# VectorE's visits in two edge stages of a four-layer graph network: from straight code to a loop on the engine, with more buffers

## The chip, the core and the metric

The kernel runs on one core of one Trainium2 chip. The metric is the device time of one execution in microseconds (us). The engines are TensorE (PE in the profile, its weight loads PEld), VectorE (DVE), ScalarE (ACT), GpSimd (POOL) and SyncE (SP). Each has a sequencer of its own, which carries out register arithmetic, branches and semaphore waits between the engine's instructions; the profile writes these under DVEq, PEldq and so on and does not count them as busy.

## The reference, cut to what matters

Four graph layers follow each other over 3125 nodes of 128 channels and 53125 edges (two directions of 25000 pairs, and one loop edge for each node), each added to its input and normalised. The edges come sorted by target (`dst`). Two of the four layers do work on each edge, and the change lies in these two:

```python
# second layer: an MLP on each edge
msg_in = jnp.concatenate([node_features[row], node_features[col], edge_features], axis=1)
h = jax.nn.relu(msg_in @ W1.T + b1)
messages = h @ W2.T + b2
agg = jax.ops.segment_sum(messages, col, num_segments=node_features.shape[0])

# fourth layer: a filter of each edge times the row of its neighbour
h = x @ W_in.T + b_in
Wij = shifted_softplus(f_ij @ W_f.T + b_f) * rcut_ij[:, None]
x_ij = h[idx_j] * Wij
agg = jax.ops.segment_sum(x_ij, idx_i, num_segments=n_atoms)
```

The first layer is a sum over neighbours by a dense adjacency matrix, the third a softmax-weighted sum over neighbours. Neither is touched.

## The kernel before, in words

`build` runs phases one after the other: prepare, adjacency, gin (first layer), layernorm, edge_mlp (second layer), layernorm, genconv (third layer) and interaction (fourth layer). The edge stage of edge_mlp is called stage A here, that of interaction stage B.

**Pairs and visits.** The 53125 edges are cut into 208 pairs (`PAIRS`) of two groups of 128 edges. The nodes are cut into tiles, of 64 (`MW`) in stage A and of 125 (`P`) in stage B. A visit is one pair with one tile that it has edges in: a pair that reaches over a tile border is visited once for each tile. So stage A has 256 visits and stage B 232. Which pair and which tile a visit has depends on the data. A table of words is therefore made on the chip, one word for each visit, with the pair's column in its lower nine bits and the tile above them. An engine that needs them loads eight words at a time into registers (`visits_of`), takes them apart (`column_of`, `slot_of`, `tile_of`) and uses the result as an address or as a value to wait for.

**Stage A, one visit.** SyncE loads `kmat` of the visit with two transfers (the pair's targets, spread over 64 rows, and the pair's edge attributes) into one of `KB` = 3 buffers, as soon as the product of three visits ago is done. VectorE turns the targets into a matrix of ones and zeros (`by_node`). TensorE multiplies (`products`). GpSimd gathers the rows of the neighbours of a pair from `p_rows` by two indirect transfers into one of `RING` = 4 slots of `gathered`. VectorE adds the rows to the product (`add`), ScalarE takes the ReLU, VectorE makes two more matrices of ones and zeros (`by_edge`), TensorE sums over each target (`total`), and VectorE adds this to the node sums `R` (`collect`). In each visit v VectorE's order is by_node(v+1), add(v), collect(v-1), by_edge(v+1).

**Stage B, one visit.** SyncE copies the edge attributes, TensorE transposes them (for two visits at once) and multiplies them with the filter's weights, ScalarE takes Abs, Exp and Ln. VectorE's order in visit v is softplus(v), hots(v) (the matrices of ones and zeros), message(v) (two instructions: filter times cutoff times gathered row) and collect(v-2). TensorE's `total` sums the message over its targets. Gathered rows have `SLOTS` = 8 slots of two groups each, the other buffers are `DEPTH` = 4 deep.

**What sets the order.** All five engines run straight code: each visit is written out by a Python loop at build time. Waits stand between the instructions as the code has them. GpSimd's gather of pair g waits until VectorE's add (stage A, `s_add`) or message (stage B, `s_msg`) has used pair g-RING (g-SLOTS), by a count that it loads from the table `done`. It tells VectorE by `s_gd` that pair g is there two pairs later (`LAG` = 2).

In the lines of the profile of before, VectorE's part of stage A is L1260 (by_node), L1268 (by_edge, its wait L1277 stands in add), L1273 and L1279 (add) and L1287 (collect); that of stage B is L2203 (hots), L2210 (softplus), L2215 to L2219 (message) and L2229 (collect). GpSimd's gathers are L1202 and L2134. TensorE's matmuls are L1369 and L1380 in stage A, L2333, L2341 and L2351 in stage B.

## Time and profile before

| | us |
|---|---|
| median of 3 runs | 2746.03 (2744.12 to 2757.14) |
| the profiled execution | 2766.33 |
| its span, from the first to the last instruction | 2764.6 |
| TensorE, VectorE, GpSimd busy | 1951.3, 1548.7, 1359.6 |
| stage A in the span | 624 to 1368 |
| stage B in the span | 2008 to 2712 |

The profiled execution's time holds its span and 1.7 us around it. A busy time is the sum of an engine's instructions. Idle time before an instruction is put down to what released it: another engine's instruction, a transfer (DMA), "remote" (a semaphore that more than one could have raised), or "issue", where the engine waited for nothing that the profile shows, which includes the time of its sequencer. PEclk is the TensorE clock that was granted, as a share of full speed.

### The profile page before, as it was taken

Reading aid. Unit: us, or ns where it says so; the run is one execution under the profiler, and the core shown is the slowest. Engines: PE = TensorE matmul, PEld = TensorE weight load, DVE = VectorE, ACT = ScalarE, POOL = GpSimd, SP = SyncE. Lnnn points to the kernel's source line nnn. Section 1 sums busy time; section 2 is a strip of 40 time slices with the busy share of each in tenths; the row PEclk is TensorE's granted clock in tenths of the full one; section 3 lists DMA queues with packets and bytes.
Section 4 is the critical chain, followed back from the end, with each engine's and each line's share of the span. In section 5 each row is a group of like instructions: output and inputs, shape, how many; then the busy total and the mean of one; then the engine's idle time right before and its main releaser. Section 6 shows DMA issues by size and latency. Waiting matters only on the chain. (4 is left out here: it accounts for less than half of the span.)

```text
span 2764.6 us, 42960 instructions
## 1 busy us (share of the span) xinstructions
PE 1951.3 (71%) x8321; PEld 1399.4 (51%) x8321; DVE 1548.7 (56%) x4666; ACT 912.2 (33%) x2111; POOL 1359.6 (49%) x1337
## 2 busy tenths in 40 slices
PE   4886787776666676666779989899845555555557
PEld 3664454455565565665654544445534344444445
DVE  7996911144454455554455666556645555565555
ACT  3994111111111111111135062450334444444443
POOL 0001277725554554554317758587165555555550
PEclk9997988875555555555579999999866666666667
DMA  0001011123232332332311111111311111111110
GB/s 10 0 0 37 1 19 18 17 66 81 79 84 78 82 88 78 88 86 76 89 30 18 19 12 17 15 18 19 127 51 46 45 47 50 47 49 48 47 47 32
DMA packets 195712, 128.60 MB, mean 47 GB/s; under 512 B 138368, under 2 KB 177985, under 8 KB 194614
## 3 DMA queue, kind: packets, MB, share of 16 engines
q0 software_dynamic: 40256, 60.21, 9.9%
q1 hardware_dynamic: 151415, 58.11, 8.5%
q10 hardware_dynamic: 3841, 8.16, 0.9%
q8 instruction: 59, 0.97, 0.1%
q14 instruction: 141, 1.16, 0.1%
HBM read 106.83 MB, written 13.34 MB: 43 GB/s over the span
## 5 line engine op out<-in xcount | busy, mean ns | idle before, releaser
L1202 POOL DMA_INDIRECT work<-p_rows,small x416 | 396.0, 952 | 345.1 <-DVE work L1279 214.8
L2134 POOL DMA_INDIRECT adj<-h_rows,adj x416 | 395.0, 950 | 339.7 <-DVE adj L2219 189.9
L2351 PE MATMUL ps<-adj 128*128 128x125 f32 x928 | 226.2, 387 | 310.7 <-DVE adj L2229 229.7
L1369 PE MATMUL ps<-work 128*128 x1024 | 303.7, 452 | 138.5 <-DVE work L1260 91.9
L2351 PEld LDWEIGHTS ps<-adj 128*128 128x128 f32 x928 | 196.0, 283 | 399.9 <-issue 368.8
L1561 POOL DMA_INDIRECT edge_rows<-pay,small x289 | 351.2, 1215 | 88.6 <-issue 86.7
L1380 PE MATMUL ps<-small,work 128*128 128x64 f32 x1024 | 252.6, 402 | 132.7 <-issue 132.4
L1321 ACT ACTIVATE work<-work 128x256 f32<-128x256 f32 x256 | 106.6, 416 | 662.3 <-DVE work L1279 459.0
L1380 PEld LDWEIGHTS ps<-small,work 128*128 128x128 f32 x1024 | 243.4, 327 | 150.6 <-issue 150.3
L1369 PEld LDWEIGHTS ps<-work 128*128 128x128 f32 x1024 | 239.4, 324 | 155.8 <-issue 152.3
L2219 DVE SCALAR_TENSOR_TENSOR adj<-adj 128x128 f32<-128x128 f32 x464 | 145.5, 349 | 147.0 <-issue 142.7
L1923 PE MATMUL ps<-adj,extra 125*128 (+2 forms) x1092 | 222.5, 352 | 6.6 <-issue 5.3
L1923 PE MATMUL ps<-adj,work 125*128 (+2 forms) x1008 | 205.8, 360 | 23.9 <-DVE work L1652 21.3
L2341 PE MATMUL ps<-adj 112*128 112x256 f32 x464 | 209.1, 546 | 11.2 <-issue 11.0
L1279 DVE TENSOR_TENSOR work<-ps,work 128x256 f32<-128x256 f32 x256 | 107.3, 419 | 179.2 <-issue 98.1
L485 PE MATMUL ps<-work 125*125 125x500 bf16 x628 | 163.1, 403 | 38.7 <-DVE work L416 38.4
L635 POOL DMA_INDIRECT edge_rows<-pay,small x136 | 162.4, 1194 | 52.9 <-issue 52.3
L2203 DVE TENSOR_SCALAR adj<-adj 128x125 f32<-128x125 f32 x464 | 145.8, 354 | 58.4 <-issue 50.9
L2281 ACT ACTIVATE adj<-ps 128x256 f32<-128x256 f32 x232 | 88.4, 381 | 257.0 <-remote 102.9
L1923 PEld LDWEIGHTS ps<-adj,extra 125*128 (+1 forms) x1092 | 105.3, 97 | 116.9 <-issue 24.3
L1923 PEld LDWEIGHTS ps<-adj,work 125*128 (+1 forms) x1008 | 99.9, 99 | 123.3 <-issue 30.4
L485 PEld LDWEIGHTS ps<-work 125*125 125x125 bf16 x628 | 114.8, 192 | 87.1 <-DVE work L416 62.7
(388 smaller groups left out, 3153.0 us busy)
## 6 DMA issues: line engine op xcount, KB each, us to landing
work<-dst_all SPq DMA_DIRECT2D x256, 64.0 KB
work<-edge_attr SPq DMA_DIRECT2D x256, 64.0 KB
edge_rows<-pay,small POOLq DMA_INDIRECT x425
work<-p_rows,small POOLq DMA_INDIRECT x416
adj<-h_rows,adj POOLq DMA_INDIRECT x416
adj<-adj SPq DMA_DIRECT2D x232, 24.0 KB
pay<-edge_pay SPq DMA_DIRECT2D x106, 46.9 KB
adj<-edge_rows ACTq DMA_DIRECT2D x1, 2496.0 KB
```

What stands on the lines that cost most here:

```text
L485: eng.matmul(ps[0:P, parity * WG + k, 0:WCOLS], lows[k][:, v, :], ring[k][v], start=v == 0, stop=v == F - 1).then_inc(s_used, 1)
L635: eng.indirect_dma_start(edge_rows[:, :], bass.IndirectOffsetOnAxis(ap=place[:, k:k + 1], axis=0), pay[:, k * ROW:(k + 1) * ROW], None).th ...
L1202: eng.indirect_dma_start(gathered[:, at:at + D], None, p_rows[:, :], bass.IndirectOffsetOnAxis(ap=src_i[:, c:c + 1], axis=0)).then_inc(s_g ...
L1369: ins = eng.matmul(PROD[v % 2][:, k * D:(k + 1) * D], kmat[b][:, k * EW:(k + 1) * EW], qw[:, bass.ds(w * D, D)], start=True, stop=True)
L1380: ins = eng.matmul(SUM[v % 2], rows[v % 2][:, k * D:(k + 1) * D], hot[v % 2][:, k * MW:(k + 1) * MW], start=k == 0, stop=k == PAIR - 1)
L1561: eng.indirect_dma_start(edge_rows[:, :], bass.IndirectOffsetOnAxis(ap=place[:, k:k + 1], axis=0), pay[:, k * ROW:(k + 1) * ROW], None).th ...
L1923: ins = eng.matmul(ps[:, j, 0:cw], part_of(p, s), cols, start=first, stop=last, skip_group_check=True)
L2134: eng.indirect_dma_start(gathered[:, at:at + D], None, h_rows[:, :], bass.IndirectOffsetOnAxis(ap=row3_i[:, c, DST_C:DST_C + 1], axis=0)). ...
L2203: ins = eng.tensor_scalar(hot[v % DEPTH][:, k * P:(k + 1) * P], iota, tile_v[:, v:v + 1], rows_t[:, bass.ds((c + k) * ROW + SRC_C, 1)], AL ...
L2219: ins = eng.scalar_tensor_tensor(msg[b][:, k * D:(k + 1) * D], soft[b][:, k * D:(k + 1) * D], rows_t[:, bass.ds((c + k) * ROW + RCUT_C, 1) ...
L2341: eng.matmul(PROD[v % DEPTH], attr_t[f % 2], w_f[:, cols], start=True, stop=True).then_inc(s_prod, 1)
L2351: ins = eng.matmul(SUM[v % 2], msg[b][:, k * D:(k + 1) * D], hot[b][:, k * P:(k + 1) * P], start=k == 0, stop=k == PAIR - 1)
```

## The change

- VectorE's visits are a loop on the engine (`eng.Fori`), eight visits a turn: in stage A visits 1 to 248 in 31 turns, with visit 0 ahead and the last seven behind it as straight code; in stage B visits 8 to 231 in 28 turns, with the first eight ahead.
- At the start of a turn ten words of the table are loaded from an address in the loop's register (`visits_from`), where before eight words were loaded for eight visits.
- Waits that held a constant now hold a value worked out from the loop's register. Behind each such wait stands an empty instruction of its own (`eng.nop(nofuse=True)`), so that the wait is no longer part of the instruction that follows. The column of `tile_v` is addressed by the register as well. `add` in stage A has one wait fewer (on `s_tot`).
- `KB` goes from 3 to 4, `RING` from 4 to 8 slots. `gathered` of stage A moves out of `work` into the buffer `extra`, which it fills.
- The code of TensorE, ScalarE, GpSimd and SyncE stays straight, and but for the buffer numbers it is the same.

```diff
@@ -58,7 +58,7 @@
 MW = 64
 MT = -(-N // MW)
 VISITS = PAIRS + MT - 1
-KB, RING, LAG = 3, 4, 2
+KB, RING, LAG = 4, 8, 2
 EDGE_VISITS, SLOTS, DEPTH = PAIRS + NT - 1, 8, 4
 assert PAIRS == 2 * TP and VISITS == 256 and EDGE_VISITS % 8 == 0 and N - (MT - 1) * MW < MW
 
@@ -1027,7 +1027,7 @@
     NGR, NQ = len(groups), len(quads)
 
     l_ = Words(work)
-    gathered, dst_f = l_(EW, RING * PAIR * D), l_(EW, PAIR * PAIRS)
+    gathered, dst_f = G["extra"][0:EW, 0:RING * PAIR * D], l_(EW, PAIR * PAIRS)
     rows = [l_(EW, PAIR * D) for _ in range(2)]
     kmat = [l_(128, PAIR * EW) for _ in range(KB)]
     tile_v = l_(EW, VISITS)
@@ -1095,6 +1095,13 @@
             at, engines=[eng.engine], min_val=0, max_val=(MT - 1) * 512 + PAIR * (PAIRS - 1),
             skip_runtime_bounds_check_because="each word is made of a pair below PAIRS and a tile below the tile count")
         return dict(zip(range(max(v, 0), min(v + n, VISITS)), words))
+
+    def visits_from(eng, v, n):
+
+        _, words = nc.values_load_multi_w_load_instructions(
+            visit[0:1, bass.ds(v, n)], engines=[eng.engine], min_val=0, max_val=(MT - 1) * 512 + PAIR * (PAIRS - 1),
+            skip_runtime_bounds_check_because="each word is made of a pair below PAIRS and a tile below the tile count")
+        return words
 
     WITHIN = "both parts of a visit's word are bounded by the way the table is made"
 
@@ -1254,53 +1261,65 @@
             eng.nop(nofuse=True).then_inc(s_tab, 1)
             eng.wait_ge(s_clear, 1)
 
-            def by_node(v):
-                b = v % KB
-                eng.wait_ge(s_km[b], 32 * (v // KB + 1))
-                eng.tensor_scalar(kmat[b][0:MW, :], kmat[b][0:MW, :].bitcast(I32), node[:, 0:1], tile_v[0:MW, v:v + 1],
-                                  ALU.subtract, ALU.is_equal).then_inc(s_ht, 1)
-
-            def by_edge(v, word):
+            def by_node(v, u):
+                b = u % KB
+                eng.wait_ge(s_km[b], (v // KB + 1) * 32 if isinstance(v, int) else (v - u) * (32 // KB) + (u // KB + 1) * 32)
+                eng.nop(nofuse=True)
+                eng.tensor_scalar(kmat[b][0:MW, :], kmat[b][0:MW, :].bitcast(I32), node[:, 0:1],
+                                  tile_v[0:MW, bass.ds(v, 1)], ALU.subtract, ALU.is_equal).then_inc(s_ht, 1)
+
+            def by_edge(v, u, word):
                 c = column_of(word)
-                if v >= 2:
+                if not isinstance(v, int) or v >= 2:
                     eng.wait_ge(s_tot, v - 1)
+                    eng.nop(nofuse=True)
                 for k in range(PAIR):
-                    ins = eng.tensor_scalar(hot[v % 2][:, k * MW:(k + 1) * MW], iota, tile_v[:, v:v + 1],
+                    ins = eng.tensor_scalar(hot[u % 2][:, k * MW:(k + 1) * MW], iota, tile_v[:, bass.ds(v, 1)],
                                             dst_f[:, bass.ds(c + k, 1)], ALU.add, ALU.is_equal)
                 ins.then_inc(s_hot, 1)
 
-            def add(v, word):
+            def add(v, u, word):
                 eng.wait_ge(s_gd, nc.s_assert_within((word & 511) >> 1, 0, PAIRS - 1,
                                                      skip_runtime_bounds_check_because=WITHIN) + 1)
+                eng.nop(nofuse=True)
                 eng.wait_ge(s_prod, v + 1)
-                if v >= 2:
-                    eng.wait_ge(s_tot, v - 1)
                 eng.nop(nofuse=True)
-                eng.tensor_tensor(rows[v % 2], PROD[v % 2], gathered[:, bass.ds(slot_of(word, RING) * D, PAIR * D)],
+                eng.tensor_tensor(rows[u % 2], PROD[u % 2], gathered[:, bass.ds(slot_of(word, RING) * D, PAIR * D)],
                                   ALU.add).then_inc(s_add, 1)
 
-            def collect(v, word):
+            def collect(v, u, word):
                 eng.wait_ge(s_tot, v + 1)
-                if v:
+                eng.nop(nofuse=True)
+                if not first_of_all(v):
                     eng.wait_ge(s_r, v)
+                    eng.nop(nofuse=True)
                 r = R[:, bass.ds(tile_of(word) * MW, MW)]
-                eng.tensor_tensor(r, r, SUM[v % 2], ALU.add).then_inc(s_r, 1)
-
-            words = visits_of(eng, 0, 8)
-            by_node(0)
-            by_edge(0, words[0])
-            for v in range(VISITS):
-                if v % 8 == 6 and v + 2 < VISITS:
-                    words = {k: words[k] for k in words if k >= v - 1}
-                    words.update(visits_of(eng, v + 2, 8))
+                eng.tensor_tensor(r, r, SUM[u % 2], ALU.add).then_inc(s_r, 1)
+
+            words = visits_of(eng, 0, 2)
+            by_node(0, 0)
+            by_edge(0, 0, words[0])
+            by_node(1, 1)
+            add(0, 0, words[0])
+            by_edge(1, 1, words[1])
+            AHEAD = VISITS - 8
+            with eng.Fori(0, AHEAD // 8) as i:
+                words = visits_from(eng, i * 8, 10)
+                for u in range(1, 9):
+                    v = i * 8 + u
+                    by_node(i * 8 + (u + 1), u + 1)
+                    add(v, u, words[u])
+                    collect(i * 8 + (u - 1), u - 1, words[u - 1])
+                    by_edge(i * 8 + (u + 1), u + 1, words[u + 1])
+            words = visits_of(eng, AHEAD, 8)
+            for v in range(AHEAD + 1, VISITS):
                 if v + 1 < VISITS:
-                    by_node(v + 1)
-                add(v, words[v])
-                if v:
-                    collect(v - 1, words[v - 1])
+                    by_node(v + 1, v + 1)
+                add(v, v, words[v])
+                collect(v - 1, v - 1, words[v - 1])
                 if v + 1 < VISITS:
-                    by_edge(v + 1, words[v + 1])
-            collect(VISITS - 1, words[VISITS - 1])
+                    by_edge(v + 1, v + 1, words[v + 1])
+            collect(VISITS - 1, VISITS - 1, words[VISITS - 1])
 
             for j, c0, cw in PIECES:
                 eng.wait_ge(s_o, j + 1)
...
@@ -2195,23 +2221,26 @@
             eng.wait_ge(s_one, 2)
             eng.wait_ge(s_clear, 1)
 
-            def hots(v, word):
+            def softplus(v, u):
+                b = u % DEPTH
+                eng.wait_ge(s_ln, v + 1)
+                eng.nop(nofuse=True)
+                eng.scalar_tensor_tensor(soft[b], PROD[b], 0.0, soft[b], ALU.max, ALU.add).then_inc(s_sp, 1)
+
+            def hots(v, u, word):
                 c = column_of(word)
-                if v >= DEPTH:
-                    eng.wait_ge(s_tot, v - DEPTH + 1)
+                if not isinstance(v, int) or v >= DEPTH:
+                    eng.wait_ge(s_tot, v - (DEPTH - 1))
+                    eng.nop(nofuse=True)
                 for k in range(PAIR):
-                    ins = eng.tensor_scalar(hot[v % DEPTH][:, k * P:(k + 1) * P], iota, tile_v[:, v:v + 1],
+                    ins = eng.tensor_scalar(hot[u % DEPTH][:, k * P:(k + 1) * P], iota, tile_v[:, bass.ds(v, 1)],
                                             rows_t[:, bass.ds((c + k) * ROW + SRC_C, 1)], ALU.add, ALU.is_equal)
                 ins.then_inc(s_hot, 1)
 
-            def softplus(v):
-                b = v % DEPTH
-                eng.wait_ge(s_ln, v + 1)
-                eng.scalar_tensor_tensor(soft[b], PROD[b], 0.0, soft[b], ALU.max, ALU.add).then_inc(s_sp, 1)
-
-            def message(v, word):
-                b, c, at = v % DEPTH, column_of(word), slot_of(word, SLOTS)
+            def message(v, u, word):
+                b, c, at = u % DEPTH, column_of(word), slot_of(word, SLOTS)
                 eng.wait_ge(s_sp, v + 1)
+                eng.nop(nofuse=True)
                 eng.wait_ge(s_gd, nc.s_assert_within((word & 511) >> 1, 0, PAIRS - 1,
                                                      skip_runtime_bounds_check_because=WITHIN) + 1)
                 eng.nop(nofuse=True)
@@ -2221,25 +2250,32 @@
                                                    gathered[:, bass.ds((at + k) * D, D)], ALU.mult, ALU.mult)
                 ins.then_inc(s_msg, 1)
 
-            def collect(v, word):
+            def collect(v, u, word):
                 eng.wait_ge(s_tot, v + 1)
-                if v:
+                eng.nop(nofuse=True)
+                if not first_of_all(v):
                     eng.wait_ge(s_r, v)
+                    eng.nop(nofuse=True)
                 r = S[:, bass.ds(tile_of(word) * P, P)]
-                eng.tensor_tensor(r, r, SUM[v % 2], ALU.add).then_inc(s_r, 1)
-
-            words = {}
-            for v in range(EDGE_VISITS):
-                if v % 8 == 0:
-                    words = {k: words[k] for k in words if k >= v - 2}
-                    words.update(visits_of(eng, v, 8))
-                softplus(v)
-                hots(v, words[v])
-                message(v, words[v])
+                eng.tensor_tensor(r, r, SUM[u % 2], ALU.add).then_inc(s_r, 1)
+
+            words = visits_of(eng, 0, 8)
+            for v in range(8):
+                softplus(v, v)
+                hots(v, v, words[v])
+                message(v, v, words[v])
                 if v >= 2:
-                    collect(v - 2, words[v - 2])
+                    collect(v - 2, v - 2, words[v - 2])
+            with eng.Fori(1, EDGE_VISITS // 8) as i:
+                words = visits_from(eng, i * 8 - 2, 10)
+                for u in range(8):
+                    softplus(i * 8 + u, u)
+                    hots(i * 8 + u, u, words[u + 2])
+                    message(i * 8 + u, u, words[u + 2])
+                    collect(i * 8 + u - 2, u, words[u])
+            words = visits_of(eng, EDGE_VISITS - 2, 2)
             for v in (EDGE_VISITS - 2, EDGE_VISITS - 1):
-                collect(v, words[v])
+                collect(v, v, words[v])
 
         @block.scalar
         def _(eng):
```

VectorE in stage A, one visit before, from by_node to collect (`work` holds `kmat`, the gathered rows and the sums, `ps` is PSUM, `small` the matrices of by_edge; ISA and REGISTER_ALU are the sequencer's):

```order
L1260 TENSOR_SCALAR work<-work 64x256
L1273 ISA
L1279 REGISTER_ALU
L1279 ISA
L1279 TENSOR_TENSOR work<-ps,work 128x256
L1287 ISA
L1287 TENSOR_TENSOR work<-work,ps 128x64
```

The same stretch of one visit after, inside the loop:

```order
L1268 ISA
L1268 TENSOR_SCALAR work<-work 64x256
L1282 ISA
L1285 REGISTER_ALU
L1287 REGISTER_ALU
L1287 ISA
L1287 TENSOR_TENSOR work<-ps,extra 128x256
L1297 ISA
L1297 TENSOR_TENSOR work<-work,ps 128x64
```

The engine's instructions stand in the same order. An address computation (L1268) and a register operation for a wait's value (L1285) are new, and the gathered rows come from `extra`. Waits that are instructions of their own are not among these rows: with them and by_edge, a visit has 15 instructions before (5 of the engine, 10 of the sequencer, 3 of these pure waits) and 21 after (5, 16 and 6).

VectorE in stage B, one visit before, from softplus to the first half of message (`adj` holds all the buffers of the stage):

```order
L2210 SCALAR_TENSOR_TENSOR adj<-ps,adj 128x256
L2203 REGISTER_ALU
L2203 ISA
L2203 TENSOR_SCALAR adj<-adj 128x125
L2203 ISA
L2203 TENSOR_SCALAR adj<-adj 128x125
L2215 ISA
L2219 ISA
L2219 REGISTER_ALU
L2219 ISA
L2219 SCALAR_TENSOR_TENSOR adj<-adj 128x128
```

The same stretch of a visit after, inside the loop:

```order
L2226 REGISTER_ALU
L2228 SCALAR_TENSOR_TENSOR adj<-ps,adj 128x256
L2236 ISA
L2236 REGISTER_ALU
L2236 ISA
L2236 TENSOR_SCALAR adj<-adj 128x125
L2236 ISA
L2236 TENSOR_SCALAR adj<-adj 128x125
L2244 ISA
L2248 ISA
L2248 REGISTER_ALU
L2248 ISA
```

Here too the order is kept, a register operation for the wait's value (L2226) and an address computation (L2236) are new. A visit has 18 instructions before (6 of the engine, 2 pure waits) and on average 25 after (6 of the engine, 6 pure waits). A loop's body is 169 instructions in stage A and 199 in stage B, for eight visits; before, VectorE's code of the stages was 3912 and 4277 instructions.

## Rows read from the trace of the kernel before

**Rows 1.** the page, its first line and the busy times

```profile
span 2764.6 us, 42960 instructions
...
PE 1951.3 (71%) x8321; PEld 1399.4 (51%) x8321; DVE 1548.7 (56%) x4666; ACT 912.2 (33%) x2111; POOL 1359.6 (49%) x1337
```

**Rows 2.** windows of stages A and B: us, busy PE PEld DVE ACT POOL, PEclk, DMA

```profile
624.00:1368.00 744.00, 482.62 (x2040) 447.82 (x2038) 372.97 (x1274) 106.16 (x255) 390.06 (x410) 0.51 0.31 82
2008.00:2712.00 704.00, 386.05 (x1473) 295.26 (x1474) 399.06 (x1363) 320.39 (x798) 389.12 (x410) 0.67 0.18 47
```

**Rows 3.** the page, costliest groups: busy, mean ns, idle before and its releaser

```profile
L1202 POOL DMA_INDIRECT work<-p_rows,small x416 | 396.0, 952 | 345.1 <-DVE work L1279 214.8
L2134 POOL DMA_INDIRECT adj<-h_rows,adj x416 | 395.0, 950 | 339.7 <-DVE adj L2219 189.9
...
L1561 POOL DMA_INDIRECT edge_rows<-pay,small x289 | 351.2, 1215 | 88.6 <-issue 86.7
...
L1279 DVE TENSOR_TENSOR work<-ps,work 128x256 f32<-128x256 f32 x256 | 107.3, 419 | 179.2 <-issue 98.1
```

**Rows 4.** timeline of VectorE in stage A: start us, length us

```profile
935.40 0.42 DVE L1279 TENSOR_TENSOR work<-ps,work 128x256 f32<-128x256 f32 x1 [0.42 <-issue]
...
937.11 0.42 DVE L1279 TENSOR_TENSOR work<-ps,work 128x256 f32<-128x256 f32 x1
...
938.84 0.41 DVE L1279 TENSOR_TENSOR work<-ps,work 128x256 f32<-128x256 f32 x1
```

**Rows 5.** timeline of VectorE at the start of stage B

```profile
2019.28 0.35 DVE L2219 SCALAR_TENSOR_TENSOR adj<-adj 128x128 f32<-128x128 f32 x1 [5.94 <-issue]
...
2032.08 0.42 DVE L2210 SCALAR_TENSOR_TENSOR adj<-ps,adj 128x256 f32<-128x256 f32 x1
...
2033.74 0.42 DVE L2210 SCALAR_TENSOR_TENSOR adj<-ps,adj 128x256 f32<-128x256 f32 x1
```

**Rows 6.** timeline of GpSimd over the start of stage B

```profile
2001.77 0.94 POOL L2134 DMA_INDIRECT adj<-h_rows,adj  x1 [0.30 <-issue]
...
2026.77 0.95 POOL L2134 DMA_INDIRECT adj<-h_rows,adj  x1 [0.30 <-issue]
2032.74 0.94 POOL L2134 DMA_INDIRECT adj<-h_rows,adj  x1 [5.02 <-DVE adj L2219]
```

**Rows 7.** one line (L2219) at 2012 to 2030: count, ns min/median/max

```profile
L2219 DVEq FUSED_REGOPS  x5: 691/699/1396, 2011.5 to 2024.1; - x5
```

**Rows 8.** the same line at 2031.5 to 2036

```profile
L2219 DVEq FUSED_REGOPS  x9: 53/65/99, 2031.5 to 2034.8; - x9
```

**Rows 9.** single lines of VectorE in stages A and B, whole span

```profile
L1277 DVEq EVENT_SEMAPHORE  x254: 21/21/707, 628.4 to 1367.1; - x127
...
L2203 DVEq FUSED_REGOPS  x464: 4/76/961, 2008.2 to 2718.4; - x155
...
L2203 DVEq ALU_OP  x232: 5/40/983, 2008.1 to 2718.1; - x116
...
L2217 DVEq EVENT_SEMAPHORE  x232: 2/21/706, 2008.7 to 2718.8; - x116
```

**Rows 10.** groups of VectorE in stage A, 640 to 1340

```profile
L1260 DVE TENSOR_SCALAR work<-work 64x256 f32<-64x256 int32 x240 | 101.5, 423 | 17.1 <-issue 10.5 <-DMA work<-edge_attr 5.9
```

**Rows 11.** the loading of words, and a loop of VectorE elsewhere (L371)

```profile
L1094 DVEq TENSOR_LOAD <-small x32: 593/598/630, 621.3 to 1341.2; - x32
...
L371 DVEq ALU_OP  x19: 40/40/40, 53.5 to 225.6; - x19
L371 DVEq COMPARE_BRANCH  x19: 50/56/73, 53.5 to 225.7; - x19
```

**Rows 12.** a loop of TensorE (L1923) at 1480 to 1484

```profile
L1923 PEldq FUSED_REGOPS  x24: 46/46/79, 1480.0 to 1484.0; - x24
```

**Rows 13.** the same loop at 1485.5 to 1488.5

```profile
L1923 PEldq FUSED_REGOPS  x11: 3/15/702, 1485.9 to 1488.4; - x11
```

**Rows 14.** the page, DMA queue of instructions: packets, MB, share

```profile
q14 instruction: 141, 1.16, 0.1%
```

5 lines of the change are left out of this document (added).

## The prediction, made before the changed kernel had run

> **What bounds the kernel now.** I read the page first: no engine is near full over the span; PE, the busiest, has 71% [rows 1]. Then the windows of the two edge stages [rows 2]: in stage A PE is busy 482.62 of 744 us and VectorE 372.97, in stage B 386.05 and 399.06 of 704 us. Nothing is full there either, and the table of groups shows why the shares mislead: the stages alternate between a fast and a slow condition. In stage A three `add`s in a row start at 935.40, 937.11 and 938.84 [rows 4], so a visit takes 1.71 us when nothing disturbs; 256 visits would be 438 us. In stage B the softplus of two visits start 1.66 us apart at 2032.08 and 2033.74 [rows 5]; 232 visits would be 385 us. So some 306 us of A and 319 us of B are stalls.
>
> What the stalls are, the start of stage B shows best. GpSimd issues 21 gathers without a pause, 1.25 us apart, from 2001.77 to 2026.77; then it has no free slot and waits until 2032.74 [rows 6]. While it gathers, VectorE's message at 2019.28 is 5.94 us late with the releaser "issue" [rows 5], which means its own sequencer, and the register operations of that line take 691 to 1396 ns each [rows 7]. As soon as GpSimd has stopped, the same operations take 53 to 99 ns [rows 8] and VectorE does a visit in 1.66 us. So GpSimd fills its slots, slows the others, runs out of slots, waits for VectorE (214.8 us in A, 189.9 in B [rows 3]), and begins again. GpSimd's own floor is 416 gathers by 1.25 us = 520 us in each stage.
>
> Two causes would look like this. Either the engines can't get their instructions (the code of both stages is straight), or they can't get rid of something that each executed instruction leaves behind. A loop mends the first and not the second. Against the first: a loop of TensorE's in the third layer, whose code is short, has register operations of 46 ns at 1480 to 1484 [rows 12], and one of 702 ns with the rest at a median of 15 ns at 1485.5 to 1488.5 [rows 13]. The same pattern (one long, the following ones nearly nothing, as when a blocked exit opens) thus comes in a loop too. For the first: that stage gathers nearly without pause (289 gathers of 1215 ns, 88.6 us idle [rows 3]) and suffers little. I hold the second for likelier. On this the Trainium skill has a rule on either side. The page "Runtime: NRT & Kernel Launch", section "Instruction fetch mechanics", says that code is fetched ahead in blocks and crossing to the next is mostly hidden, while a taken branch out of the window costs a fetch, so straight code is preferred; by it the change would gain nothing. The trace has 141 packets of instructions with 1.16 MB [rows 14], 0.1% of the DMA engines' time, which agrees. 
>
> **The change part by part.** The sum is made on the profiled execution (2766.3 us), which is 20.3 us over the median of the runs; I carry differences over to the median.
>
> 1. *More sequencer work in a visit.* In A six more instructions: three pure waits net, and three register operations or address computations. In the trace a pure wait takes 21 ns (L1277, L2217), a register operation 40 ns and an address computation 76 ns [rows 9]. With one more wait counted for the one in `add` that now stands alone, A has 4 x 21 + 2 x 40 = 164 ns a visit, by 256 = 42 us. In B it is 4 x 21 + 3 x 76 = 312 ns, by 232 = 72 us. VectorE's visit in B is 1.66 us of instructions back to back, so there it lies on the path in the fast stretches; in A VectorE has 0.42 us idle before an add in such a stretch [rows 4], so it is partly hidden. In the slow stretches GpSimd sets the pace. I take half of 114: **+57**. Bounds: 0 (all hidden) to 6 x 1.71/15 = 0.68 us in A and 7 x 1.66/18 = 0.65 us in B, if each instruction costs as much as the mean of a visit's 15 and 18: 175 + 150 = 325 us. A middle bound: the kernel has 42960 instructions in 2764.6 us [rows 1], 0.064 us each; 256 x 6 + 232 x 7 = 3160 more would be 203 us if it is their number that the stalls are made of.
>
> 2. *Loop turns.* 31 + 28 = 59 turns by 40 ns for the count and 56 ns for the branch [rows 11] is 6 us; ten words instead of eight, at 598/8 = 75 ns a word [rows 11], is 59 x 150 ns = 9 us. Some of it falls into waits: **+9**. The bounds are 0 and 59 x 1 us, should a turn's start have to fetch its code.
>
> 3. *Waits on the loop's values.* A wait that stands alone holds back what stands behind it on VectorE as the fused one did: behind s_km by_node and add, behind s_ln the hots. The order of the engine's instructions is the same, so no new work queues behind a wait. **0**; the edit's own instructions are in 1.
>
> 4. *The wait on s_tot in `add` goes.* The matmul it waits for ran before the collect and by_edge ahead of it, which wait for it already. **0**.
>
> 5. *Four load buffers.* by_node is late for its load by 5.9 us, and 10.5 for "issue", of 17.1 in all [rows 10]. **-6**; bounds -17 and 0. SyncE may run one visit further ahead; its transfers then lie nearer to each other, without a change in number.
>
> 6. *Eight slots in stage A.* GpSimd waits 214.8 us for VectorE's add there [rows 3]. That is an upper bound of a gain, if its gathers were the bound. But the slots empty by VectorE's pace, and a run of gathers is what slows VectorE: with eight slots a run is up to twice as long, and so is the pause. Stage B has the eight slots now and its GpSimd waits as long (189.9). I take **0**, bounds -215 and +20.
>
> 7. *`gathered` in `extra`*: same number of bytes and partitions, another address. **0**, no row speaks for either sign; the bounds are in 6.
>
> Sum: 57 + 9 - 6 = +60. Profiled 2826, median about **2806**.
>
> **The rivals.**
> - *The stalls are instruction fetch, and the loop takes VectorE out of it, in B at least.* For it: straight code stalls where the loops of the third layer hardly do. Against it: the pattern comes in a loop too, and PE, SyncE, ScalarE and GpSimd stay straight. In B, where VectorE sets the pace, the stage would fall to the larger of 520 us (GpSimd) and 232 x (1.66 + 0.31) = 457, with 10 us of start: 530, so -174, and with A at +21 a median near 2595. If A is cured as well (TensorE, whose code stays straight, would have to be free too), A falls from 744 to 530: -214 instead of +21, near 2360.
> - *The sizes bring a gain in A.* If half of GpSimd's wait in A is on the path: -107, with the +60 near 2700. Against it stands the comparison with B in step 6.
> - *Nothing measurable.* The added instructions hide under TensorE in A and under the stalls in B: steps 2 and 5 alone are left, +3: 2749.
> - *Each instruction that is executed feeds the stalls* (slower by more than forecast). The place is both stages, the price 203 us from step 1's middle bound, less what the fast stretches hide; the point from which it decides is that VectorE's register operations are long for a larger share of a stage than now. By the full price 2949, by half of it about 2850. The page on notifications named above would have it so; no row shows how full that path is.
> - *Code is fetched in each turn.* The bodies (169 and 199 instructions) would have to be fetched 59 times. At an estimated 1 us, about a gather's 0.94 us [rows 6], that is +59 on top: 2865. The Trainium skill's rule on branches (same section of the runtime page) excludes it where the target is inside the window of two blocks of 256 instructions, and both bodies are shorter than one; no row of this case shows a miss, and the loop at L371 branches in at most 73 ns [rows 11].
>
> **How the numbers follow.** Chances: forecast (2765 to 2850) 0.42; each instruction feeds the stalls 0.13; fetch in each turn 0.03; nothing measurable 0.09; sizes 0.10; fetch cured in B or in part 0.15; cured in both 0.08. Faster by over 0.5% is 0.10 + 0.15 + 0.08 = 0.33, within 0.5% (14 us, about what a measurement of this kernel can tell) 0.09, slower 0.58. The forecast's own range is 2765 to 2850. The range for 8 in 10 reaches down to 2590, over the sizes and most of the partial cure, and up to 2890; outside are the full cure, some of the cure in B, and the upper half of the case with each instruction priced, 0.18 together.
>
> **What would show it.** Right: in the profile after, VectorE's register operations in stage B still have maxima near 700 ns and more, GpSimd still waits over 100 us in each stage, a fast visit in B is 1.9 to 2.0 us instead of 1.66 and in A 1.7 to 1.8, and stage B is longer by 30 to 70 us. Step 6 is right if GpSimd's runs in A become longer and A's length does not fall. Wrong: a VectorE without "issue" idle time before the message means that the cause was in its code's fetch; a wait for VectorE that is gone at GpSimd in A with a shorter stage means that the slots were the bound; fast stretches that are as fast as before mean that step 1 was hidden.

## The result, and the profile after

| | before | after |
|---|---|---|
| median of 10 runs, us | 2752.66 (2744.12 to 2766.77) | 2847.96 (2838.68 to 2854.33) |
| the profiled execution's span, us | 2764.6 | 2846.8 |

The ratio is 1.0339, with a 95% interval of 1.0316 to 1.0362: the changed kernel is 3.4%, or 93 us, slower. The forecast was slower by 60. The profiled execution of before is 14 us longer than its median, that of after as long as its median, so lengths taken from the two profiles make the loss look some 10 us smaller than it is.

How long the stages are is read from the first and the last start of one instruction that each visit has, `add` in A and the softplus in B. The profile of before, single lines (count, ns min/median/max, first to last start in us):

```profile
L1279 DVE TENSOR_TENSOR work<-ps,work x256: 400/425/426, 624.1 to 1367.6; 128x256 f32<-128x256 f32 x128
...
L2210 DVE SCALAR_TENSOR_TENSOR adj<-ps,adj x232: 409/419/426, 2008.1 to 2718.3; 128x256 f32<-128x256 f32 x116
```

The same two in the profile of after:

```profile
L1287 DVE TENSOR_TENSOR work<-ps,extra x256: 401/425/426, 626.1 to 1383.2; 128x256 f32<-128x256 f32 x128
...
L2228 DVE SCALAR_TENSOR_TENSOR adj<-ps,adj x232: 409/418/426, 2021.8 to 2803.7; 128x256 f32<-128x256 f32 x116
```

Stage A goes from 743.5 to 757.1 us (+13.6), stage B from 710.2 to 781.9 (+71.7). Together that is +85.3, and the span grew by 82.2; the rest of the kernel is 3 us shorter. The page after, which answers to [rows 1] and [rows 3]:

```profile
span 2846.8 us, 46002 instructions
...
L2160 POOL DMA_INDIRECT adj<-h_rows,adj x416 | 394.1, 947 | 410.1 <-DVE adj L2248 276.6
L1209 POOL DMA_INDIRECT extra<-p_rows,small x416 | 398.3, 957 | 353.0 <-DVE work L1287 225.2
```

3042 more instructions were executed. GpSimd's gathers are what they were, and it waits for VectorE longer than before, by 87 us in B and 10 in A. The timeline of VectorE in a fast stretch of B, after (start us, length us), answers to [rows 5]:

```profile
2303.49 0.42 DVE L2228 SCALAR_TENSOR_TENSOR adj<-ps,adj 128x256 f32<-128x256 f32 x1
2303.87 0.60 DVE L2236 TENSOR_SCALAR adj<-adj 128x125 f32<-128x125 f32 x2
2304.60 0.61 DVE L2248 SCALAR_TENSOR_TENSOR adj<-adj 128x128 f32<-128x128 f32 x2
2305.17 0.28 DVE L2260 TENSOR_TENSOR adj<-adj,ps 128x125 f32 x1
2305.38 0.42 DVE L2228 SCALAR_TENSOR_TENSOR adj<-ps,adj 128x256 f32<-128x256 f32 x1
```

A fast visit takes 1.89 us instead of 1.66. The hots start 0.38 us after the softplus (0.33 before) and the message 0.73 after the hots (0.60 before), where the added waits and address computations stand. In A four visits in a row take 1.82 us each at best, where before it was 1.70. And the slow stretches are still there. Lines of the sequencer in B and the loading of words in both stages, after (count, ns min/median/max):

```profile
L2244 DVEq FUSED_REGOPS  x232: 1/84/710, 2022.3 to 2804.4; - x116
...
L2234 DVEq EVENT_SEMAPHORE  x228: 3/21/717, 2044.4 to 2803.8; - x114
...
L1101 DVEq TENSOR_LOAD <-small x31: 4/1067/1108, 626.7 to 1350.2; - x31
...
L2093 DVEq TENSOR_LOAD <-adj x28: 1025/2292/2329, 2056.2 to 2787.5; - x28
```

The medians are those of before and the maxima still some 700 ns: the loop took no stall away. It hardly made any in B: register operations and waits of VectorE of over 500 ns were 213 there before, 152 us together, and are 222 now, 158 us together, though the engine executes some 1500 instructions more. In A they are 209 instead of 82, but shorter, 146 us together instead of 182.

The load is longer: ten words take 1067 ns in A, against 598 for eight [rows 11], and 2292 in B, against 1846 for eight. The start of a turn is where much of the loss stands. From the end of a visit's work to the first work of the next one, VectorE sat idle for 1.64 us (median) where B loaded eight words, and sits idle for 2.69 us now at the start of a turn; in A it was 0.27 us and is 1.48. From one softplus to the next, the 28 visits of B in which words are loaded took 121 us together and take 176; the other 203 took 589 and take 606.

The page's line on the DMA queue that brings instructions (packets, MB, share), after, where before had 141 packets [rows 14]:

```profile
q14 instruction: 84, 0.68, 0.1%
```

So the loop does save instruction fetch, and the stalls are what they were.

### The profile page after: what moved, and what is told of

The parts are those of the page before. It is cut to its first block and busy times, and to the rows that moved or that the text cites. A ratio compares the mean times of both kernels' runs of the same rounds, so it can differ in the third digit from the quotient of the medians.

```text
span 2846.8 us, 46002 instructions
## 1 busy us (share of the span) xinstructions
PE 1987.1 (70%) x8321; PEld 1411.0 (50%) x8321; DVE 1588.5 (56%) x4666; ACT 914.7 (32%) x2111; POOL 1360.1 (48%) x1337
## 5 line engine op out<-in xcount | busy, mean ns | idle before, releaser
L1209 POOL DMA_INDIRECT extra<-p_rows,small x416 | 398.3, 957 | 353.0 <-DVE work L1287 225.2
L2387 PE MATMUL ps<-adj 128*128 128x125 f32 x928 | 247.1, 415 | 360.2 <-DVE adj L2260 327.9
L2377 PE MATMUL ps<-adj 112*128 112x256 f32 x464 | 221.7, 576 | 1.0 <-issue 1.0
L2236 DVE TENSOR_SCALAR adj<-adj 128x125 f32<-128x125 f32 x464 | 143.6, 366 | 115.3 <-issue 91.3
L1277 DVE TENSOR_SCALAR small<-work 128x64 f32<-128x64 f32 x512 | 147.7, 330 | 82.8 <-issue 68.9
L1287 DVE TENSOR_TENSOR work<-ps,extra 128x256 f32<-128x256 f32 x256 | 108.4, 424 | 110.2 <-issue 72.7
L2228 DVE SCALAR_TENSOR_TENSOR adj<-ps,adj 128x256 f32<-128x256 f32 x232 | 97.4, 420 | 122.2 <-issue 107.2
L1268 DVE TENSOR_SCALAR work<-work 64x256 f32<-64x256 int32 x256 | 108.0, 422 | 98.9 <-issue 98.6
```

Of the source, the lines that this page charges most:

```text
L1209: eng.indirect_dma_start(gathered[:, at:at + D], None, p_rows[:, :], bass.IndirectOffsetOnAxis(ap=src_i[:, c:c + 1], axis=0)).then_inc(s_g ...
L1277: ins = eng.tensor_scalar(hot[u % 2][:, k * MW:(k + 1) * MW], iota, tile_v[:, bass.ds(v, 1)], dst_f[:, bass.ds(c + k, 1)], ALU.add, ALU.is ...
L2377: eng.matmul(PROD[v % DEPTH], attr_t[f % 2], w_f[:, cols], start=True, stop=True).then_inc(s_prod, 1)
L2387: ins = eng.matmul(SUM[v % 2], msg[b][:, k * D:(k + 1) * D], hot[b][:, k * P:(k + 1) * P], start=k == 0, stop=k == PAIR - 1)
```

## The experiments

The table has the number of executed instructions and the lengths of the stages, each from one profile (length: first to last start as above). Four kernels (before without gathers, the loop of two turns, the waits on ScalarE and SyncE, the four slots in B) ran on a chip on which before has a median of 2869.85 us; on the others it is 2750.91 to 2752.66. Stage A is 741 to 742 us there too, where nothing in it is changed, so ratios are compared and not times. B's length is another matter: before has no profile from that chip, and the kernel with four slots, whose total is that of before, has 726 us in B there. So B's lengths from that chip are better held against about 726 us than against 710.

| kernel | ratio to before, 95% interval | instructions | A, us | B, us |
|---|---|---|---|---|
| before | 1 | 42960 | 743.5 | 710.2 |
| after | 1.0339 (1.0316 to 1.0362) | 46002 | 757.1 | 781.9 |
| loop in B alone | 1.0312 (1.0288 to 1.0335) | 44502 | 742.1 | 788.7 |
| loop in A with the sizes | 1.0073 (1.0050 to 1.0097) | 44460 | 755.5 | 707.4 |
| the sizes alone | 0.9977 (0.9953 to 1.0001) | 42944 | 727.5 | 705.2 |
| eight waits a visit on SyncE | 1.0445 (1.0419 to 1.0471) | 46864 | 843.7 | 737.6 |
| no gathers, before | 0.8111 (0.8068 to 0.8153) | 42152 | 462.8 | 469.2 |
| loop of two turns in B | 1.0237 (1.0191 to 1.0284) | 44374 | 742.0 | 784.5 |
| waits on ScalarE (A), sixteen on SyncE (B) | 1.0331 (1.0284 to 1.0378) | 48720 | 742.3 | 813.1 |
| four slots in B | 0.9993 (0.9962 to 1.0023) | 42976 | 740.8 | 726.2 |
| fewer waits, with the sizes | 0.9934 (0.9908 to 0.9960) | 42207 | 733.2 | 698.3 |
| four load buffers alone | 0.9986 (0.9969 to 1.0003) | 42960 | 726.6 | 705.3 |
| no gathers, after | 0.8619 (0.8587 to 0.8651) | 45202 | 524.7 | 539.2 |
| fewer waits, words in place | 0.9926 (0.9898 to 0.9953) | 42207 | 736.8 | 694.7 |

Theory 1 was that the added sequencer instructions cost their own time where VectorE is on the path. Theory 2 was that each executed instruction feeds the stalls. Theory 3 was that the turns of a loop cost, because code has to be fetched at each.

### The loops apart, and the sizes apart

Loop in B alone takes the hunks of the diff from `visits_from` in `interaction` on; loop in A has those before them. The sizes alone are two lines:

```diff
-KB, RING, LAG = 3, 4, 2
+KB, RING, LAG = 4, 8, 2
-    gathered, dst_f = l_(EW, RING * PAIR * D), l_(EW, PAIR * PAIRS)
+    gathered, dst_f = G["extra"][0:EW, 0:RING * PAIR * D], l_(EW, PAIR * PAIRS)
```

> Only stage B has the loop; stage A and all sizes are those of before. Theory 1 (the added sequencer instructions of VectorE cost their own time, on its path in B and mostly hidden in A): stage B carries nearly all of the +95 us, so +65 to +80 here, with a fast visit of 1.89 us as in the changed kernel. Theory 2 (every executed instruction feeds the stalls): B has 7 x 232 = 1624 of the 3160 added instructions, so about half, +45 to +55. Theory 3 (a turn of the loop has to fetch its code): 28 of 59 turns, about half as well, and a gap at each turn's start.

> Only stage A is changed (loop, four load buffers, eight slots in the buffer extra); stage B is that of before. Theory 1: +5 to +25, since VectorE has 0.42 us idle in a fast visit of A. Theory 2: +45 to +50. Theory 3: +45 to +50. If the three are additive, this and the kernel with the loop in B alone add up to +95 within 15.

> The code of before with four load buffers and eight slots of gathered rows in extra, no loop anywhere. My step 6 has it at 0 (-17 to +20): GpSimd gathers in longer runs and VectorE is held longer. The rival that the slots bring a gain in A has it at -40 to -107. A loss of over 14 us would say that the sizes, not the loop, cost what stage A lost.

The loop in B is nearly the whole change (78.5 us in the stage, 86 by the ratio), as theory 1 had it, and rather more than its +65 to +80; half and half, as theories 2 and 3 had it, is not what happens. The loop in A with the sizes adds 20 us by the ratio. In A the sizes shorten the stage by 16 us and the loop lengthens it by 28 (727.5 to 755.5), single profiles all. The sizes' gain in total time is at the edge of what was measured, 6 us or 0.2%. All of the 28 us in A stand where words are loaded: the 31 visits with a load take some 35 us longer together, the others are as long as with the sizes alone (2.74 and 2.78 us in the mean).

### The same number of instructions on an engine that is not on the path

```diff
             for v in range(VISITS):            # SyncE, stage A, and likewise in stage B
+                for _ in range(8):
+                    eng.wait_ge(s_tab, 1)
+                    eng.nop(nofuse=True)
```

> Before, with eight more instructions a visit in both stages on SyncE, which is mostly idle: waits on a semaphore long raised, each standing alone (3904 in all, against some 3160 that the change adds on VectorE). Theory 1: no change (-10 to +10), since SyncE isn't on the path. Theory 2: +80 to +200, since the number of executed instructions is what feeds the stalls, whoever executes them. Theory 3: 0 to +10.

What theory 1 said of SyncE, that it isn't on the path, is refuted: 3904 waits that wait for nothing, on an engine that seems to have time to spare, cost 4.5%. But the stages differ. In A, which is 100 us longer, SyncE's transfers of two visits in a row start 1.79 us apart in fast stretches, where before they could be 1.36 apart and a fast visit took 1.71: SyncE had become the slowest there. (The next expectation has 1.94 us for the fast visit; the trace has too few fast visits in a row to read one.) In B the fast visit stayed at 1.67 and the stage was 27 us longer by its profile, about 22 by the totals. The next dose was made to tell these apart.

```diff
             for v in range(VISITS):            # ScalarE, stage A
                 eng.wait_ge(s_add, v + 1)
                 eng.activation(rows[v % 2], rows[v % 2], ACT.Relu).then_inc(s_relu, 1)
+                for _ in range(8):
+                    eng.wait_ge(s_add, v + 1)
+                    eng.nop(nofuse=True)
```

and sixteen instead of eight on SyncE in stage B.

> Before, with sixteen instead of eight waits of their own a visit on SyncE in stage B (3712 in all), and in stage A eight on ScalarE behind the ReLU (2048), where SyncE had them before; ScalarE has 106 us of work in the 744 of stage A. Theory 2: stage B grows in proportion, by 27.6 x 2 = 55 us (40 to 70); stage A by about 2048 x 15 ns = 31 us (20 to 50), not by the 100 of the kernel in which SyncE had them, whose fast visit of 1.94 us says that there SyncE became the bound. Theory 1: no change in A, none in B. Together theory 2 has +70 to +110.

Half of it held. Single lines, the added waits on ScalarE in A and on SyncE in B (count, ns min/median/max):

```profile
L1324 ACTq EVENT_SEMAPHORE  x2048: 6/17/786, 645.2 to 1387.9; - x187
...
L2106 SPq EVENT_SEMAPHORE  x3712: 1/17/1438, 2098.1 to 2912.0; - x196
```

2048 waits on ScalarE in A cost nothing (742.3 us). Sixteen a visit on SyncE in B cost 95 us by the ratio (87 by the stage, held against 726; 103 against 710), which is far more than twice 22 to 27. With a register operation, an address and its transfer SyncE then executes 19 a visit, one more than VectorE's 18. Its waits take 17 ns each, but they start some 50 ns apart: its transfers of two visits could start 0.71 us apart before, with eight waits 1.13 and with sixteen 1.52, nearly the 1.66 of a fast visit. The page of this kernel shows who waited for it, TensorE's transpose of the edge attributes:

```profile
L2339 PE MATMUL ps<-ident,adj 128*112 128x128 f32 x116 | 47.5, 410 | 371.1 <-DMA adj<-adj 335.9
```

Before, the same matmuls (L2333) waited 7.8 us for these transfers. So theory 2 falls in the form "whoever executes them": the waits cost where the engine that executes them has become the one that the others wait for, and nothing where it has not. Why an engine with 1.52 us of its own in a visit of 1.66 is too slow was not tried; in slow stretches its instructions take 700 ns and more like the others'.

### Loop or straight code

```diff
-            with eng.Fori(1, EDGE_VISITS // 8) as i:
+            with eng.Fori(0, 2) as i:
+                for t in range(14):
+                    words = visits_from(eng, i * 112 + (8 * t + 6), 10)
...
```

> The kernel with the loop in B alone, but with 112 visits in a turn and two turns: the same instructions for each visit, 2786 of them in a row, so nearly straight code, and one branch instead of 27. Theories 1 and 2 (what counts is the instructions that are executed, not that they are in a loop): the same time as the loop of 28 turns, +75 to +90 on before, stage B 780 to 795 us. Theory 3 (the loop's turns themselves cost, by fetch at each): +45 or less. If short bodies do save fetch, it's slower than the loop of 28 turns.

By the stage it is 784.5 us against 788.7, by the ratio it is less: 1.0237 (1.0191 to 1.0284) against 1.0312 (1.0288 to 1.0335), or +68 us (55 to 81) against +86 (79 to 92), each on its own chip. The 68 are under the +75 to +90 that was expected and over theory 3's +45. So the turns aren't the main cost, but that they cost something is not excluded, and the trace shows what: at the start of eight visits VectorE sits idle 2.72 us with the loop of 28 turns and 2.33 with the loop of two, 0.39 us less. After the branch of a turn, which itself takes 56 ns, some 0.23 us pass until the next instruction. Over 27 branches 0.39 us are 11 us. The branch of the two-turn loop goes back over some 2700 instructions, and there the pause is long (count, ns min/median/max, first to last start in us):

```profile
L2250 DVEq COMPARE_BRANCH  x2: 55/64/74, 2502.8 to 2878.4; - x2
L2250 DVEq FUSED_REGOPS  x2: 92/92/92, 2127.3 to 2506.0; - x2
```

The branch at 2502.8 is followed by nothing until 2506.0, over 3 us, and in this pause, at 2504.2, the queue that brings instructions has a packet of 8 KB. It is one case. The short turns fetch nothing anew; packets of that queue over the whole kernel, first the loop of 28 turns, then that of two:

```profile
q14 instruction: 111, 0.91, 0.1%
```

```profile
q14 instruction: 153, 1.25, 0.2%
```

So theory 3 falls: the 28 turns bring fewer packets than the 141 of before, and the cost is there with either loop. The rival that short bodies save time by saving fetch falls too: they save packets and are not faster.

### What the gathers have to do with it

```diff
-                    for k in range(PAIR):
+                    for k in range(PAIR if g < SLOTS else 0):
```

and the same in A with `RING`; GpSimd waits for a slot's transfers only for these first pairs. This was done to before and to after. These kernels don't compute the result.

> Before, with GpSimd's gathers left out in both edge stages but for the first filling of the slots (4 pairs in A, 8 in B); its waits and its signals stay, later visits use stale rows. Theory 2 (executed instructions and gathers share one way out, and the stalls are that) and the reading of the prediction both have it that the stalls vanish: stage A about 256 x 1.71 = 438 us instead of 743, stage B about 232 x 1.67 = 387 instead of 710, so about -630 us, near 2120. Should the stalls come from the instruction stream alone (fetch of straight code), they stay: both stages over 700 us.

> The changed kernel with the gathers left out as they were left out of before (that one: stage A 462.5 us, stage B 469.2). It shows what the loop costs where no gather disturbs. Own time alone: B 232 x 0.23 = 53 us more, 510 to 525; A 460 to 475. If the loop's cost were wholly in the stalls, both stages would be as in before without gathers.

Windows of the two stages without gathers, of before (us, busy PE, PEld, DVE, ACT, POOL, PEclk, DMA share, GB/s):

```profile
648.00:1113.00 465.00, 434.17 (x2044) 410.98 (x2044) 372.04 (x1278) 106.17 (x255) 3.79 (x4) 0.59 0.28 74
1833.00:2305.00 472.00, 318.18 (x1502) 236.08 (x1502) 391.34 (x1391) 322.60 (x808) 9.18 (x10) 0.84 0.07 15
```

VectorE's work is the same as in [rows 2] (373 and 399 us) and the stages are 281 and 241 us shorter (B 257, held against 726); in A, TensorE is now busy for 93% of the window. Stages without any stall were expected at 438 and 387 us, with 463 and 469 they are somewhat longer. One line of before, the message, and the same line without gathers (count, ns min/median/max):

```profile
L2219 DVEq FUSED_REGOPS  x928: 2/65/1396, 2008.8 to 2719.3; - x186
```

```profile
L2221 DVEq FUSED_REGOPS  x928: 13/70/729, 1833.6 to 2303.2; - x186
```

Of register operations and waits of over 500 ns VectorE had 82 in A and 213 in B before. Without gathers it has 1 and 8, and all nine fall into the first 15 us of a stage, while the slots are filled. So the stalls come with the gathers. That is shown; it is also the size of the whole prize, 0.8111 of the time.

Without gathers the changed kernel costs 62 us more in A and 70 in B than before. That is more than was expected: A was to stay at 460 to 475 us and has 525, B to reach 510 to 525 and has 539. In A most of it stands at the start of a turn. The timeline of VectorE there (after without gathers):

```profile
814.95 0.54 DVE L1278 TENSOR_SCALAR small<-work 128x64 f32<-128x64 f32 x2
816.97 0.40 DVE L1269 TENSOR_SCALAR work<-work 64x256 f32<-64x256 int32 x1 [1.48 <-issue]
```

All such gaps of A together are 46 us; in before without gathers they are 9, so 37 of the 62 us are theirs. The load of ten words (1067 ns) is most of such a gap; before, eight words were loaded a visit ahead of their use. In B the 28 visits in which words are loaded carry 33 of the 70 us, the other 203 carry 37, 0.18 us each. The two kernels ran on different chips; by their ratios the loss is 140 us for both stages together, against these 132. With gathers only 28 of the 62 us show in A, in B all 70 (72 to 79). So in B the loop costs with gathers what it costs without: the stalls hide nothing of it, and no growth of the stalls is needed to explain it.

### Slots and load buffers

Four slots in B is `SLOTS` at 4; four load buffers alone is the kernel with the sizes with `RING` at 4.

> Before, with four slots of gathered rows in stage B instead of eight. If what hurts is a long run of gathers (it fills something once it is longer than about four), B gets faster by 10 to 60 us, since runs of eight can no longer be. If records and gathers share a way out whose capacity is used up either way, no change (-10 to +10). If GpSimd's lead is needed, slower by 10 or more.

> The code of before with four load buffers, but still four slots of gathered rows in stage A (in extra). If the 16 us by which the sizes shortened stage A come from the load buffer (my step 5), stage A is 725 to 732 us and the ratio 0.995 to 0.999; if they come from the slots, stage A is 740 to 745 and the ratio 1.000.

The slots don't matter to the total: 0.9993 with four slots in B. Its one profile has the stage at 726.2 us, 16 more than before's profile on another chip. The total shows no loss (7 us could hide in its interval), so most of the 16 are the chip's. In A, 726.6 us with four slots and 727.5 with eight: the 16 us come from the fourth load buffer or from the place of the gathered rows in `extra`, which were not tried apart, and not from the slots. They are an upper value: the totals have 4 to 6 us.

### Fewer instructions, and less time in them

```diff
                 eng.wait_ge(s_gd, ...)
-                eng.wait_ge(s_prod, v + 1)
                 if v >= 2:
-                    eng.wait_ge(s_tot, v - 1)
+                    eng.wait_ge(s_r, v - 1)
                 eng.nop(nofuse=True)
+                eng.wait_ge(s_prod, v + 1)
```

The same in B with `s_r` and `s_sp`; `collect` then needs no wait on `s_r` of its own.

> The sizes of the change (four load buffers, eight slots) with straight code as before, and 738 of VectorE's instructions fewer: the wait on s_tot in add goes, and the waits on s_r share the instruction that waits for the gathered rows (A: two fewer a visit, B: one). If each sequencer instruction of VectorE costs what the loops showed (B 78.6 us for 1542 = 51 ns, A 28 us for some 1500 = 18 ns), it gains 231 x 51 + 507 x 18 ns = 21 us over the kernel with the sizes alone (ratio 0.9977), so a ratio of about 0.990. If a single instruction fewer is hidden, 0.997 to 1.000.

0.9934, so 18 us faster than before and faster than after, if by less than the 0.990 that I had expected: B goes from 705.2 to 698.3 us with 231 instructions fewer, and A shows no gain on the sizes alone (733.2 against 727.5, single profiles). Whether the waits or the sizes carry it is not settled, as the two intervals overlap.

The last one takes time from VectorE and no instruction: a word of padding puts stage B's table at a multiple of 32 bytes.

```diff
-    group_id, one16, passed, iota_v = (...)
+    group_id, one16, passed, _, iota_v = (..., free(TP, 1), free(TP, EDGE_VISITS))
```

> The kernel with the sizes and fewer waits, and one word of padding ahead of stage B's table of words, so that eight words begin at a multiple of 32 bytes, as they do in stage A. There a load of eight words takes 598 ns on VectorE, in B, 4 bytes off such a place, 1846 ns, and the loop's ten words take 1067 and 2292 ns. If the place is the reason, VectorE's load in B falls to about 600 ns, and since the visit that follows it is late by it, B gains 28 x 1.25 = 35 us: ratio to before about 0.981 (0.9934 without the padding). If the load is hidden in the stalls, 0.990 to 0.993. If the place is not the reason, the load stays at 1846 ns and the ratio at 0.993.

The load of eight words in B with fewer waits, first at the old place:

```profile
L2067 DVEq TENSOR_LOAD <-adj x29: 18/1846/1980, 1987.3 to 2683.0; - x29
```

and at the new place:

```profile
L2068 DVEq TENSOR_LOAD <-adj x29: 14/596/733, 1987.1 to 2679.3; - x29
```

The place is the reason, 1250 ns a load are gone, 36 us over 29 loads, and the stage is 3.6 us shorter, the ratio the same. The visits in which words are loaded did become shorter, by 25 us together, and the others longer, by 21. So a microsecond that is added or taken at one place of a visit need not show in the stage: here it did not, while the loop's added time in B did in full. What makes the difference was not tried; a loop with its words in place, or with eight words a turn, would tell whether the 55 us at the turn starts of B can be had back. This kernel has the lowest ratio of those that compute everything, though it isn't told apart from the one before it.

## Why the prediction was right, and where its sizes were off

**What bounds the kernel.** Confirmed: the stalls go with the gathers, remain in a loop, and leave when the gathers do (I had 438 and 385 us for stages without stalls; without gathers they take 463 and 469, since word loads take time in both and VectorE waits 55 us for ScalarE in B). Of the two causes weighed, code that can't be fetched fast enough falls for VectorE: the changed kernel fetches 57 packets of instructions fewer and has the same stalls. The other one, that something which each instruction leaves behind can't get out, was not shown: what fits it is the form of the stalls (one long operation, then some of nearly nothing), against it stands that some 1500 more instructions of VectorE in B made 9 more long operations.
**How near the forecast came.** 2848 us lies in the range of 2765 to 2850 by 2 us, and one of the rivals, each instruction feeds the stalls at half price, had named about 2850. So the number alone does not decide for the forecast; the experiments do. Of the signs that were named, the maxima near 700 ns, GpSimd's waits of over 100 us and the direction in both stages came; the fast visits (1.89 and 1.82 us) and B's loss (72 to 79 us) lie just outside what was given for them.

**Step 1, more sequencer work (+57 forecast).** The mechanism is right and the size is off. In A the loop costs 28 us in all. The sum for A also counts two register operations of 40 ns where the text has three, register operations or address computations; with one of 76 ns more it would be 61 us instead of 42. In B I had 72 us and took half, since in the slow stretches GpSimd would set the pace; the stage lost 72 to 79. The failed thought is that added instructions hide in a slow stretch: without gathers B loses 70 us, with them as much, so nothing hides, and GpSimd waits for VectorE, not the reverse (its wait rose by 87 us, [rows 3]). The half of B's 72 that I took away, 36 us, is about what the forecast is short of, 33 us. That the price of 72 us came true is in part luck: the fast visit rose by 0.23 us, not 0.31, which is 53 us over 232 visits, and the rest came from the turns' starts. The middle bound, 0.064 us for each of 3160 instructions, would have given 203 us, which is too much.

**Step 2, turns (+9).** This was mis-sized most. The branch and the count take what I had (56 and 45 ns), but some 0.2 us pass after the branch, which the loop at L371 does not show. I had 75 ns for a further word, by eight words in 598 ns; the two further words cost 469 ns in A and 446 in B. And in A the load no longer lies ahead of its use. VectorE's idle time at a turn's start rose by 1.21 us in A and by 1.05 in B, 67 us over 59 turns, where I had priced 15. Not all of it need be on the path, as the last experiment shows.

**Steps 3, 4 and 7 (0).** Nothing speaks against them; they were not tried by themselves.

**Step 5, load buffers (-6).** -16 in the stage for this or for the place of the rows, -4 to -6 in the totals.

**Step 6, slots (0).** Right: 726.6 and 727.5 us. Its sign in the list of what would show it was wrong, for GpSimd's runs of gathers did not become longer: between 640 and 1340 us they were some 83 of 4.7 gathers before and some 98 of 3.9 after.

**The rivals.** Fetch cured: refuted by the packets that are saved while the stalls stay. Fetch in each turn: refuted, since 28 turns bring no packets of their own; a pause of 0.2 us after the branch is there, not the 1 us of the estimate. A gain by the slots: refuted. Nothing measurable: refuted. "Each instruction feeds the stalls": not borne out. It fits the added waits on SyncE, but these made SyncE the engine that the others wait for, which is enough to explain them; on ScalarE in A they cost nothing, and on VectorE in B the number of long operations stayed. In A it rose, but their time together fell.

## What to carry to other kernels

Look at one visit within a turn and at one that starts a turn before you price a loop: here a loop on the engine kept the work the same, added six or seven sequencer instructions to the 15 or 18 of a visit, and made the engine sit idle for 1.1 to 1.2 us more at each turn's start. Waits on a loop's register that must stand alone, addresses by register, and the loading of what a turn needs are what it costs; the branch itself is a fraction of that, as long as it doesn't go back far. Don't take it that such instructions hide in stalls: try it without what makes the stalls. And an engine that is idle by the page can become the one that all wait for by added waits alone, since each takes some 50 ns of its sequencer and not the 17 ns of its row.

## What the runs showed of the hardware

- While GpSimd issues indirect gathers, sequencer instructions of VectorE, SyncE and ScalarE, of 17 to 84 ns at the median, take up to 700 to 1438 ns. Without gathers the long ones of VectorE, loads aside, go from 82 and 213 in the two stages to 1 and 8, and the stages together are 36% shorter.
- Waits on SyncE that stand alone and wait for nothing, 17 ns each at the median, start some 50 ns apart. Sixteen a visit on SyncE in stage B cost 95 us, eight 22 to 27, and eight a visit on ScalarE in stage A nothing.
- After a taken branch of VectorE over a body of 199 instructions, 0.2 us pass until the next instruction; after the one that goes back over some 2700 it was 3.2 us, with a packet of instructions fetched within them.
- A load of eight words into registers takes 598 ns at a multiple of 32 bytes and 1846 ns at 4 bytes short of one; ten take 1067 ns in stage A and 2292 in B.
- One chip ran the kernel before in 2869.85 us and others in about 2751; stage A, where nothing in it was changed, was as long on it as on the others.
